# Turning the relative outputs on ScalarE, and a new order of the steps after attention

## The edit

ScalarE gets four copies per quarter, which turn `o_rel[c]` into token order in `o_nat[c]`, behind a new semaphore. VectorE adds `o_all[c]` to that in one instruction. The load of quarter 2 of the relative outputs moves from GpSimd to SyncE, behind the last store of attention in program order. On VectorE the reciprocal of the last sums moves up by one normalisation, and the statistics of quarters 0, 1 and 2 now stand together between the residual of quarter 2 and the normalisation of quarter 3.

```diff
@@ SyncE
                 in_pairs(sp, pair)
+                sp.wait_ge(s_score, NS * NP)
+                sp.wait_ge(s_rst, 16 * (NP - 1))
+                load_relative(sp, 2)
                 sp.wait_ge(s_rst, 16 * (NP + 1))
                 load_relative(sp, 3)
@@ GpSimd
                         load_outputs(pool, 2)
-                        load_relative(pool, 2)
                         load_inverses(pool, 2)
@@ ScalarE, after the last read_heads
+                for c in range(4):
+                    act.wait_ge(s_rel[c], 16 * HD)
+                    nat = o_nat[c].rearrange("p (n j c) -> p j n c", j=4, c=4)
+                    for u in range(4):
+                        last = nc.scalar.copy(nat[:, :, :, u],
+                                              o_rel[c].rearrange("p (j r n) -> p j r n", j=4, r=4)[:, :, 3 - u, :])
+                    last.then_inc(s_turned, 1)
@@ VectorE, normalised(c)
                     dve.wait_ge(s_all[c], 32)
-                    dve.wait_ge(s_rel[c], 16 * HD)
-                    nat, heads = (a[c].rearrange("p (n j c) -> p j n c", j=4, c=4) for a in (o_nat, o_all))
-                    for u in range(4):
-                        last = v.tensor_tensor(nat[:, :, :, u], heads[:, :, :, u],
-                                               o_rel[c].rearrange("p (j r n) -> p j r n", j=4, r=4)[:, :, 3 - u, :],
-                                               ALU.add)
-                    step(last)
+                    dve.wait_ge(s_turned, c + 1)
+                    step(v.tensor_tensor(o_nat[c], o_nat[c], o_all[c], ALU.add))
                     v.tensor_tensor(o_nat[c], o_nat[c], o_inv[c], ALU.mult).then_inc(s_nat, 1)
@@ VectorE, order
                 normalised(0)
-                normalised(1)
                 dve.wait_ge(s_sum, 64)
                 v.reciprocal(sums[:, 3], sums[:, 3]).then_inc(s_inv, 1)
+                normalised(1)
                 residual(0)
                 normalised(2)
                 residual(1)
-                next_statistics(0)
                 residual(2)
+                for c in range(3):
+                    next_statistics(c)
                 normalised(3)
-                for c in range(1, 3):
-                    next_statistics(c)
                 next_layer(0)
                 residual(3)
                 next_statistics(3)
```

More of the change, by code:

```diff
@@ L259, in macaron_block @@
         s_rel = [sem(f"relative_outputs_loaded{c}") for c in range(4)]
+        s_turned = sem("relative_outputs_in_token_order")
         s_nat = sem("outputs_normalised")
```

## The program it belongs to

```python
# x: (16, 256, 128) float32, 16 heads of 8
x = x + 0.5 * ffn(layernorm(x))       # 8 experts, top-512 tokens each
x = x + attn(layernorm(x))
x = x + 0.5 * ffn(layernorm(x))

def attn(x):
    scores = (Q @ K.T + Q . rel_k) / SCALE     # causal
    p = softmax(scores)
    out = p @ V + einsum('bhqk,qkd->bhqd', p, pev[idx])   # second term: the relative outputs
    return out.transpose(0, 2, 1, 3).reshape(b, s, D) @ Wo.T
```

## Baseline

| what | value |
|---|---|
| time, median of 3 runs | 912.86 us (912.68 to 914.15) |
| profiled execution | 914.15 us, span 912.4 us |
| PE, DVE, ACT, POOL busy | 657.4, 512.4, 287.3, 225.9 us |
| last reduction of attention ends (VectorE) | 677.4 us |
| `next_layer(1)` ends its first four tiles | 711.1 us |
| statistics of one quarter: BATCH_NORM_STATS2 x8, AGGREGATE x8, one more | 1.64 + 0.64 + 0.17 us |
| `residual`, both halves of a quarter | 1.22 to 1.28 us |
| reciprocal of the last sums (VectorE) | 0.95 us |
| projection of a quarter, L1098 x16 | 3.79, 2.02, 2.02, 3.78 us |
| ScalarE's last copy out of attention ends | 671.5 us |

### Profiler output for the unedited kernel

How to read it: one execution, slowest core, us unless ns; L and a number is a source line. 1 busy time by engine, 2 the same in 40 slices (tenths; PEclk the granted TensorE clock), 3 DMA queues, 4 the chain that set the end, 5 groups by cost and what they waited for, 6 DMA issues and landing times.

```text
span 912.4 us, 29231 instructions
## 1 busy us (share of the span) xinstructions
PE 657.4 (72%) x12366; PEld 531.7 (58%) x12366; DVE 512.4 (56%) x1725; ACT 287.3 (31%) x457; POOL 225.9 (25%) x227
## 2 busy tenths in 40 slices
PE   3611999830866999997999799999964711699850
PEld 3500467520426888886888688988854700366540
DVE  7977322144734566664767476767669777613210
ACT  2291143350533223332232223232320274043410
POOL 2000558853442000000000000013120000348864
PEclk9555599975775599998999999999887555579985
DMA  5083113325396324241424133434351506013322
GB/s 129 27 259 92 41 30 43 42 26 150 135 253 183 58 59 72 66 74 28 93 43 93 26 82 53 88 61 94 80 119 46 184 25 165 25 30 45 45 29 20
DMA packets 97612, 73.27 MB, mean 80 GB/s; under 512 B 24890, under 2 KB 90579, under 8 KB 97363
## 3 DMA queue, kind: packets, MB, share of 16 engines
q1 hardware_dynamic: 84050, 56.49, 25.7%
q0 software_dynamic: 13440, 14.95, 9.8%
HBM read 44.34 MB, written 27.01 MB: 78 GB/s over the span
## 4 chain that ended last, share of the span: by engine, by line
PE 51%; DVE 17%; POOL 14%; issue 10%; DMA 5%; ACT 1%; DVEq 0%; SPq 0%; POOLq 0%; ACTq 0%
PE banks L1003 11%; PE banks L1006 10%; PE banks L1028 5%; PE banks L1069 5%; PE banks L1059 5%; POOL out_dram L562 5%; POOL x_mid L562 5%; POOL arena L551 3%; DVE arena L1120 3%; PE banks L1020 2%; PE banks L845 2%; DVE arena L1146 2%; DMA x_mid<-arena 1%; DVE arena L1367 1%; PE banks L867 1%
## 5 line engine op out<-in xcount | busy, mean ns | idle before, releaser
L784 ACT ACTIVATE arena<-banks 128x1024 f32<-128x1024 f32 x96 | 98.3, 1024 | 224.4 <-PE banks L1028 224.3
L1367 DVE TRANSPOSE_TENSOR_REDUCE arena<-banks 128x32 f32<-128x1024 f32 x96 | 120.0, 1250 | 57.6 <-PE banks L1006 56.8
L1003 PE MATMUL banks<-arena 128*128 128x32 bf16 x3072 | 127.2, 194 | 18.3 <-issue 11.7
L1003 PEld LDWEIGHTS banks<-arena 128*128 128x128 bf16 x3072 | 106.6, 101 | 38.5 <-issue 35.7
L1006 PE MATMUL banks<-arena 64*128 64x32 bf16 x3072 | 109.2, 175 | 0.1
L1006 PEld LDWEIGHTS banks<-arena 64*128 64x128 bf16 x3072 | 89.8, 94 | 9.9 <-issue 0.2
L551 POOL DMA_INDIRECT arena<-table,arena x64 | 61.7, 964 | 126.3 <-DVE arena L1277 107.7
L609 POOL COPY arena<-arena 128x576 f32 (+1 forms) x8 | 5.3, 668 | 317.1 <-PE banks L1059 317.1
L715 ACT ACTIVATE arena<-banks,arena 128x512 f32<-128x512 f32 x64 | 44.0, 687 | 94.0 <-PE banks L932 94.0
L1028 PE MATMUL banks<-arena 128*128 128x64 bf16 x1536 | 65.7, 199 | 0.8 <-issue 0.8
L932 PE MATMUL banks<-arena 128*128 128x512 f32 x128 | 64.8, 643 | 1.8 <-DVE arena L1309 1.8
(11 more groups left out here) (180 smaller groups left out, 1012.7 us busy)
## 6 DMA issues: line engine op xcount, KB each, us to landing
query_parts<-arena SPq DMA_DIRECT2D x8, 768.0 KB, 5.5
arena<-query_parts SPq DMA_DIRECT2D x16, 384.0 KB
table<-arena SPq DMA_DIRECT2D x2, 2176.0 KB, 9.4
arena<-in_L_ffn_fc2s_dram SPq DMA_DIRECT2D x4, 1024.0 KB, 10.3
arena<-query_parts SPq DMA_DIRECT2D x16, 256.0 KB
key_parts<-arena SPq DMA_DIRECT2D x8, 384.0 KB, 5.7
arena<-key_parts SPq DMA_DIRECT2D x8, 384.0 KB
head_outputs<-arena SPq DMA_DIRECT2D x128, 18.0 KB
```

The costliest lines, as they stand in the source:

```text
L784: nc.scalar.activation(dst, psum[:, 2 * r:2 * r + 2, :].rearrange("p u (h n) -> p u h n", h=H), ACT.Exp, scale=HD ** -0.5).then_inc(s_prob, 1)
L1003: pe.matmul(sc[:, :, 2 * a:2 * a + 2], rel_k[:, y:y + P], q_st[:, r, :, q0 + 2 * a:q0 + 2 * a + 2], start=(a == 0), stop=False, skip_group ...
L1367: step(v.tensor_reduce(mp, psum[:, 2 * (s % 3):2 * (s % 3) + 2, :].rearrange("p u (h n) -> p (u h) n", n=32), AX.X, ALU.max, apply_transpo ...
```

## Expected

The prediction took VectorE to bound the kernel after attention's last reduction. Waits of 4.5 us come in and 3.4 us of saved adds go out, plus 1.1 us, for 913.9 us, range 911.5 to 916.3.

## Measured

Slower: a run takes 0.68% more time than it did.

The changed kernel took 919.72 us (median of 12 runs, 916.47 to 923.72), the kernel before 912.79 us beside it (12 runs, 909.65 to 917.18): a ratio of 1.0068, 95% interval 1.0045 to 1.0092. The change makes the kernel some 6 to 7 us slower, outside the range of the prediction (911.5 to 916.3). The profiled execution of the changed kernel took 923.29 us, its span is 921.6 us.

The account below looks back on a forecast made before the run.

Parts of the forecast that it names:

- the bound: After attention's last reduction VectorE sets the pace, busy 7.53 of the first 7.60 us, with the chain through it to 711.2.
- the saving: On VectorE, per quarter, four turned adds (2.08 us) give way to one plain add (1.23 us); four quarters save about 3.4 us.
- the estimate of 1.6 to 2 us: ScalarE's four turning copies for one quarter, estimated from a copy of 512 elements that took 0.59 us.
- the sign of the load's move: Quarter 2, loaded behind SyncE's last store, is turned at 687.4, later than VectorE gets to it at about 684.5.
- the forecast 7.0: VectorE gets to quarter 2 at about 684.5, after two normalisations of 2.46, the reciprocal and the first residual.
- the size of that wait: VectorE waits 2.9 us for quarter 2, its pieces issued at 678.1 to 683.3 and there at about 685.7.
- such a crowd: Towards slower: the pieces of quarter 2 land later in the crowd with the outputs and inverses; 916 us, chance of slower 0.33.
- the least landing: A piece of quarter 2 was taken to land 2.3 us after its issue, the least in the profile.
- the projections laid open: The residual of quarter 2, no longer hidden behind statistics, waits about 1 us for its projection.
- its slower tail: Projections of quarter 2 run at the low clock after a longer idle stretch, for 916 us; chance of slower 0.33.
- the 0.3 us forecast at the last residual: The last projection starts at about 703 instead of 697.34, so VectorE's last residual waits another 0.3 us.
- the prediction's central case: For the whole change, 4.5 us of waits come in and 3.4 go out: plus 1.1, for 913.9 us.

## Looking back

### Why the prediction was wrong

Here the stage is the time from the end of attention's last reduction to the first transposes for `next_layer(1)`. The main cause of the measured loss (ratio 1.0068, a stage of 40.73 us instead of 33.71) is that the load of quarter 2 of the relative outputs was issued behind the last store, so that VectorE, which bounds this stage, stood still for 7.44 us. With that load alone back on GpSimd the kernel took 911.77 us against 914.52 us before (ratio 0.9957) and the stage fell to 31.81 us. The late load does this only together with the rest: moved alone, in the kernel before, it cost 1.6 us in the stage, gained 1.6 us ahead of it, and cost no time that the runs resolve (ratio 0.999, 0.9972 to 1.0008).

- **What was right: the bound and the saving.** The prediction took VectorE for the bound of the stage and a saving of 3.4 us for the four quarters. A quarter's normalisation fell from 3.23 to 2.39 us, four times 0.84 are 3.4 us. ScalarE's four copies took 1.90 to 1.99 us for quarters 2 and 3, at the upper end of the estimate of 1.6 to 2 us.
- **What was right: the sign of the load's move.** The prediction let quarter 2 come later than VectorE wants it. VectorE reached it 6.9 us after the last reduction, close to the forecast 7.0.
- **What failed: the size of that wait.** The prediction said 2.9 us, with every issue at the 0.65 us of the queue on its own and a landing of 2.3 us, the least in the trace. Measured were 7.44 us. Two terms were short. First, the piece right behind the 256 KB store took 2.68 us to issue; the queue was no longer on its own. It took 2.72 us with the load's move alone in the kernel before, and 2.49 and 2.51 us in two more kernels with this place. Second, the last piece landed after 5.00 us: the reciprocal, moved up, started the 512 KB reload of the inverses at 685.53 us, 1.5 us before the issue of the last piece. The pieces issued 1.1 us or more before that reload landed after 2.3 to 2.5 us, all but the slow first one. With the reciprocal alone put back, the landing was 2.43 us, the wait 4.68 us and the ratio 1.0033. The two terms were 2.1 and 2.7 us short, and the turning with its hand-over took 0.3 us more than forecast; the sum had 0.65 us too much elsewhere, as it counted the landing from the end of the last issue and the profile counts it from the start. The prediction named such a crowd as a risk, but the sum was made with the least landing, and it did not follow what the early reciprocal starts.
- The DMA share was 1.01 between 688 and 693 us, while pieces of quarters 2 and 3 and the inverses were on their way. The Trainium skill (DMA: Bandwidth & Descriptors, Queues, rings and completion order) says that each DMA engine takes turns between the queues that have work for it, packet by packet. The numbers agree with such sharing: 2.4 us to land without the inverses in the way, 5.0 us with them.
- **What failed: the projections laid open.** The prediction gave 1 us to the wait of the residual of quarter 2. It was 1.63 + 0.93 = 2.6 us. TensorE had been idle 8.75 us before that; the granted clock, 1.00 from 688 to 693 us, was 0.50 from 694 to 697 us (1.2 GHz), and the projections took 3.67 us instead of 2.02 at 1.00 in the kernel before. The Trainium skill (TensorE: Matmul & The Clock Gate, What's actually happening) gives 1.2 and 2.4 GHz as the engine's two levels, and these durations, 1.8 to 1, are near to a halved clock. With the old order of VectorE, statistics covered all but 0.31 us of that wait, at 3.75 us of projections. The prediction had this case as its slower tail, at 916 us, and did not see that a long wait for quarter 2 brings it about.
- **What did not come:** the 0.3 us forecast at the last residual.
- **What the prediction did not have: a gain ahead of the stage.** It gave the part before the last reduction no term. With GpSimd no longer loading quarter 2, a gap of TensorE in the last relative outputs was gone, and the last 13.1 us of attention became 11.5 us. This held in all five kernels with the load on SyncE. Without these 1.6 us the loss would have been larger: they are luck, and their cause stays open.

So the two failures and the load's move are one chain. Beside a late quarter 2 each step of the new order costs over 2.5 us of the stage (2.53 for the statistics, 2.67 for the reciprocal), while with quarter 2 in time both together save 0.7 us (32.51 to 31.81 us). With the old order and everything else kept, the kernel took 913.57 us against 913.07 us (ratio 1.0016, 0.9994 to 1.0038): the saved adds and the late load then about cancel. That is near the prediction's central case for the whole change, plus 1.1 us, but VectorE waited 4.76 us for quarter 2 there and not 2.9, and the 1.6 us ahead of the stage helped.

What holds the issue of the first piece for 2.7 us was not taken apart. It appeared in all four kernels that put it right behind the store of `relative_outputs`. In the kernel before and in the two kernels with the load on GpSimd, the first load behind the store waits until the store has landed, and there all issues of the line take 0.61 to 0.67 us. Why the queue takes that long there stays open.

### What to carry to other kernels

When a load moves to another place in an engine's DMA order, cost it with its neighbours: the issue behind a large store, and every transfer that the same change starts earlier on another queue. Take the landing from a stretch as crowded as the new one, not the least in the trace. When two instructions change places on the bounding engine, look for what the later one used to hide: the statistics here cost nothing where they stood and 2.5 us when they were moved, once the data came late. And read the kernel ahead of the place as well: a stage that is 1.6 us longer beside a time that has not changed means that something else became shorter.

### What the runs showed of the hardware

- A piece of 64 KB took 2.5 to 2.7 us to issue on SyncE right behind a 256 KB store just issued on the same queue, and 0.61 us as a rule. Right behind the last stores of `head_outputs`, in the kernel with quarter 2 ahead of the last store, the first piece took 0.66 us and the second 1.94 us.
- In seven kernels (all but the one with quarter 2 ahead of the last store), a 64 KB piece that SyncE issued 0.8 us or more ahead of the 512 KB reload of the inverses landed 2.2 to 2.5 us after its issue (4.3 to 4.6 us for the slow first one). In the six in which pieces went out beside the reload, those issued less than 0.5 us ahead of it or in the next 1.5 us took 3.2 to 5.2 us.
- With the load of quarter 2 issued by GpSimd, TensorE had a gap of 1.3 to 1.5 us in the last relative outputs, in three kernels; with it issued by SyncE none, in five. The cause is open.
- An add of 256 elements per partition, strided by four on two of its three operands, took VectorE 0.58 us, four in a row 2.08 us; the plain add of 1024 took 1.22 us. ScalarE's strided copy of 256 took 0.63 us, four in a row 1.90 us.
